# Moving most of the first graph convolution's matmuls into the last blocks of the edge stage

**Profile.** How to read it: one execution, slowest core, us unless ns; L and a number is a source line. 1 busy time by engine, 2 the same in 40 slices (tenths; PEclk the granted TensorE clock), 3 DMA queues, 4 the chain that set the end, 5 groups by cost and what they waited for, 6 DMA issues and landing times.

```text
span 892.0 us, 17900 instructions
## 1 busy us (share of the span) xinstructions
PE 706.9 (79%) x4407; PEld 440.3 (49%) x4407; DVE 476.6 (53%) x2220; ACT 282.0 (32%) x537; POOL 415.7 (47%) x428
## 2 busy tenths in 40 slices
PE   0468777878787878788656666799999999999993
PEld 0245555555555555555444444545555555545552
DVE  6755888888888888888533333100411241151135
ACT  2122444444444444445422222300021021111116
POOL 6776777777777777777777777000000000000000
PEclk9995789798979797979976778799999999999997
DMA  8311111111111112112221122200000000000022
GB/s 218 95 55 52 56 52 55 55 57 55 56 56 56 56 56 59 56 56 62 60 59 58 56 59 59 82 1 0 0 1 0 0 1 0 0 0 1 0 75 75
DMA packets 30673, 41.20 MB, mean 46 GB/s; under 512 B 9650, under 2 KB 21866, under 8 KB 30514
## 3 DMA queue, kind: packets, MB, share of 16 engines
q0 software_dynamic: 13712, 27.62, 10.9%
q1 hardware_dynamic: 15196, 11.09, 4.2%
q10 hardware_dynamic: 1734, 2.14, 0.9%
HBM read 35.74 MB, written 5.06 MB: 46 GB/s over the span
## 4 chain that ended last, share of the span: by engine, by line
PE 53%; DVE 15%; POOL 13%; issue 11%; ACT 2%; DVEq 2%; DMA 2%; ACTq 0%; POOLq 0%
PE acc L1603 22%; PE acc L1516 11%; POOL R L933 10%; PE acc L1636 6%; DVE R L1263 5%; PE pst L1439 5%; DVE R L1261 4%; DVE R L1274 3%; PE acc L1487 3%; PE pst L1589 2%; POOL A L933 2%; DMA R<-scaled_rows,row_col 1%; PE pst L1441 1%; PE acc L1557 1%; DMA out_dram<-A 1%
## 5 line engine op out<-in xcount | busy, mean ns | idle before, releaser
L933 POOL DMA_INDIRECT R<-scaled_rows,row_col x399 | 390.5, 979 | 130.0 <-issue 116.1
L1516 PE MATMUL acc<-R 128*128 128x384 f16 (+13 forms) x1402 | 197.8, 301 | 63.8 <-DMA R<-scaled_rows,row_col 50.7
L1603 PE MATMUL acc<-A,Yhl 128*128 (+1 forms) x1036 | 198.4, 352 | 1.0 <-DVE Yhl L810 1.0
L1261 DVE TENSOR_SCALAR R<-iota,lo_col 128x128 f16<-128x128 f16 x625 | 167.4, 281 | 37.8 <-PE acc L1487 31.4
L1516 PEld LDWEIGHTS acc<-R 128*128 128x128 f16 x1402 | 119.9, 112 | 120.4 <-DVE R L1274 40.0
L1263 DVE TENSOR_SCALAR R<-iota,key_col 128x125 f16<-128x125 f16 x625 | 171.6, 290 | 0.0
L1487 PE MATMUL acc<-R 128*128 128x125 f16 x625 | 106.4, 241 | 57.4 <-DVE R L1263 32.7
L1603 PEld LDWEIGHTS acc<-A,Yhl 128*128 (+1 forms) x1036 | 101.3, 98 | 93.2 <-issue 1.2
L1274 DVE TENSOR_SCALAR R<-iota,rel_col 128x384 f16<-128x384 f16 x416 | 113.6, 324 | 47.0 <-PE acc L1516 46.8
L1487 PEld LDWEIGHTS acc<-R 128*128 128x128 f16 x625 | 57.1, 102 | 110.2 <-DVE R L1263 95.8
L1063 ACT ACTIVATE A<-acc 128x500 f32 (+2 forms) x157 | 88.4, 584 | 62.5 <-PE acc L1487 60.8
(11 more groups left out here) (180 smaller groups left out, 467.4 us busy)
## 6 DMA issues: line engine op xcount, KB each, us to landing
R<-scaled_rows,row_col POOLq DMA_INDIRECT x399
x_rows<-U SPq DMA_DIRECT2D x25, 64.0 KB
R<-degree_roots SPq DMA_DIRECT2D x1, 1600.0 KB, 6.2
U<-in_x_dram SPq DMA_DIRECT2D x24, 64.0 KB
out_dram<-A SPq DMA_DIRECT2D x6, 256.0 KB, 2.8
A<-in_x_dram ACTq DMA_DIRECT2D x2, 420.0 KB, 4.7
scaled_rows<-A SPq DMA_DIRECT2D x2, 420.0 KB
A<-in_x_dram ACTq DMA_DIRECT2D x2, 360.0 KB, 6.4
```

The costliest lines, as they stand in the source:

```text
L933: pool.indirect_dma_start(out=where[:, i, :], out_offset=None, in_=rows[:, :], in_offset=bass.IndirectOffsetOnAxis(ap=index, axis=0)).then ...
L1261: nc.vector.tensor_scalar(aoh[:, t % AHS, 0:P], iota16[:, 0:P], lo_col[:, bass.ds(c, 1)], None, ALU.is_equal)
L1516: v = nc.tensor.matmul(acc[:, h % 2, (c0 - HALF * h) * T:(c1 - HALF * h) * T], rows[:, i, part * F:(part + 1) * F], oh[:, i % OHS, (c0 - b ...
L1603: nc.tensor.matmul(acc[:, c, 0:CH], lhs, rhs, start=(isinstance(s, int) and half == 0), stop=False)
```

**Timings so far.**

| | before |
|---|---|
| median of 3 runs | 894.17 us (893.26 to 895.79) |
| the profiled execution | 893.9 us, span 892.0 us |
| TensorE matmul, busy | 706.9 us (79%) |
| TensorE weight load, busy | 440.3 us (49%) |
| VectorE, busy | 476.6 us (53%) |
| ScalarE, busy | 282.0 us (32%) |
| GpSimd, busy | 415.7 us (47%) |
| TensorE's granted clock, mean | 0.883 of full speed |

**Computes.**

```
x = layernorm(x + elu(segment_sum(x[src] @ W_w[etype], dst) + x @ W_res + b_res))
A = D^-1/2 (adjacency + I) D^-1/2
h = relu(batch_norm(A @ (x @ W1) + b1))
h = relu(batch_norm(A @ (h @ W2) + b2))
h = relu(A @ (h @ W3) + b3)
h = A @ (h @ W3) + b3
out = layernorm(x + h)
```

**Modification.** Five chunks of the first convolution now accumulate while blocks 18 to 24 are still being worked on. After an edge batch TensorE takes one source block's ten matmuls (five chunks, two halves); there are three source blocks in block 18, four in each of blocks 19 to 22, two in block 23, one in block 24, and two between the steps of the last chain. A sixth chunk (24 source blocks) and eight source blocks of the seventh fill the last block's chain. After the chain each of the six has its last source block left, and the seventh has 17. The five chunks lie in PSUM banks 2 to 6; so the late blocks' small products move to the bank `pst` and the steps that share it wait for its readers. The diagonal is added to `A` in block 18 alone, and the last block's `x` rows get a buffer of their own.

```diff
+EREST = E - (KT - 1) * P
+EARLY = 5
+DONE = 3 + 4 * (NB - 4 - A1)
+assert DONE + 3 == NB - 3
...
-            return BATCH[:2] if last else BATCH
+            return [(0, B_ENDS + 1), (B_ENDS + 1, LASTT)] if last else BATCH
...
-            with rounds(A1 + 1, NB - 1) as j:
+            body(A1 + 1, 0)
+            with rounds(A1 + 2, NB - 2) as j:
                 body(j, 0)
+            body(NB - 2, 0)
...
+        def is_late(j, na):
+            return na == 0 and (not isinstance(j, int) or j > A1)
+
+        def turned(late):
+
+            return pst[:, 2, :] if late else acc[:, 4, 0:F]
+
+        def y_of(late):
+            return pst[:, 3, :] if late else acc[:, 5, 0:F]
+
+        def bank_of(c, q):
+            return (c + 2) % NCH if q == 0 else c
+
+        ORDER = [*range(EARLY), NCH - 1, NCH - 2]
...
+                def all_loops(q):
+
+                    for s in range(NB * q // 3, NB * (q + 1) // 3):
+                        v = add_loops(s, min(P, DW - P * s))
+                    v.then_inc(k_id, 1)
...
+                if is_at(j, A1 + 1):
+                    dve.wait_ge(k_av, NEV + 2)
+                    all_loops(0)
...
-                if not isinstance(j, int) and na == 0:
-                    dve.wait_ge(k_av, NEV + 2)
-                    for k in range(4):
-                        add_loops((j - A1 - 1) * 4 + k)
...
+            def residual_turn(m, late):
+                if is_at(m, NB - 1):
+                    pe.wait_ge(k_xe, 16)
+                    pe.wait_ge(k_z, m)
+                else:
+                    pe.wait_ge(k_ldm, 16 * m + 16)
+                if late:
+                    pe.wait_ge(k_yl, m - is_at(m, NB - 1))
+                nc.tensor.transpose(pst[:, 0, :], x_end if is_at(m, NB - 1) else xs1, ident).then_inc(k_rt, 1)
...
+            def embed(m, late):
                 pe.wait_ge(k_zs, 2 * m + 2 - is_at(m, NB - 1))
                 if not isinstance(m, int) or m:
                     pe.wait_ge(k_z, m)
                 pe.wait_ge(k_rh, m + 1)
+                if late:
+                    pe.wait_ge(k_hbx, m)
...
+            def finish_turn(m, late):
                 pe.wait_ge(k_ob, m + 1)
-                nc.tensor.transpose(acc[:, 4, 0:F], ob1, ident).then_inc(k_tx, 1)
-
-            def finish_y(m):
+                if late:
+                    pe.wait_ge(k_rh, m + (1 if is_at(m, NB - 1) else 2))
+                    pe.wait_ge(k_yl, m + 1)
+                nc.tensor.transpose(turned(late), ob1, ident).then_inc(k_tx, 1)
+
+            def finish_y(m, late):
                 pe.wait_ge(k_hbx, m + 1)
                 pe.wait_ge(k_yl, m + 1)
-                nc.tensor.matmul(acc[:, 5, 0:F], hb1, Wc[:, 0, :], start=True, stop=True).then_inc(k_y, 1)
+                if late:
+                    pe.wait_ge(k_z, m + (1 if is_at(m, NB - 1) else 2))
+                    pe.wait_ge(k_rh, NB if isinstance(m, int) and m >= NB - 3 else m + 2)
+                nc.tensor.matmul(y_of(late), hb1, Wc[:, 0, :], start=True, stop=True).then_inc(k_y, 1)
...
+            def early_chunks(s):
+
+                for half in range(2):
+                    for c in range(EARLY):
+                        if isinstance(s, int):
+                            lhs, rhs = Yhl[:, s, half * F:(half + 1) * F], A[:, s, c * CH:(c + 1) * CH]
+                        else:
+                            lhs = Yhl[:, bass.ds(s, 1), half * F:(half + 1) * F].rearrange("p a f -> p (a f)")
+                            rhs = A[:, bass.ds(s, 1), c * CH:(c + 1) * CH].rearrange("p a f -> p (a f)")
+                        nc.tensor.matmul(acc[:, bank_of(c, 0), 0:CH], lhs, rhs, start=False, stop=False,
+                                         skip_group_check=True)
...
+            def late_chunk(c, blocks):
+
+                for s in blocks:
+                    for half in range(2):
+                        nc.tensor.matmul(acc[:, bank_of(c, 0), 0:CH], Yhl[:, s, half * F:(half + 1) * F],
+                                         A[:, s, c * CH:(c + 1) * CH], start=(s == 0 and half == 0), stop=False,
+                                         skip_group_check=True)
...
+                def source(q):
+
+                    if is_at(j, A1 + 1):
+                        s = q - 1
+                        if q == 0:
+                            pe.wait_ge(k_av, NEV + 2)
+                            for c in range(EARLY):
+                                clear(bank_of(c, 0))
+                            return
+                    elif not isinstance(j, int):
+                        s = (j - A1 - 2) * 4 + 3 + q
+                    else:
+                        s = DONE + q + 2 * (j - NB + 2)
+                    if is_at(j, A1 + 1):
+                        pe.wait_ge(k_id, 1)
+                    else:
+                        pe.wait_ge(k_id, 3)
+                    early_chunks(s)
...
                 if not first:
-                    residual_turn(j - 1)
+                    residual_turn(j - 1, late)
                 groups(0)
                 edges(0)
+                if late and not last:
+                    source(0)
                 if is_at(j, A0):
                     degree_columns()
                 if older:
-                    finish_turn(j - 2)
+                    finish_turn(j - 2, late)
                 groups(1)
                 if not first:
-                    embed(j - 1)
+                    embed(j - 1, late)
+                if last:
+                    source(0)
+                    residual_turn(j, True)
+                    late_chunk(NCH - 1, range(0, 4))
+                    finish_y(j - 2, late)
                 edges(1)
-                if older:
-                    finish_y(j - 2)
+                if late and not last:
+                    source(1)
+                if older and not last:
+                    finish_y(j - 2, late)
                 groups(2)
                 if not last:
                     edges(2)
+                if late and (not isinstance(j, int) or j == A1 + 1):
+                    source(2)
                 groups(3)
                 if not last:
                     edges(3)
+                if late and (not isinstance(j, int) or j == A1 + 1):
+                    source(3)
                 if first:
                     group_columns()
                 if is_at(j, 1):
@@ -1545,28 +1652,20 @@
                     nc.tensor.matmul(acc[:, 4, 0:3 * F], ones[:], wtmp, start=True, stop=True).then_inc(k_wp, 1)
                     degrees()
...
-            residual_turn(NB - 1)
-            embed(NB - 1)
-            finish_turn(NB - 2)
-
-
-
-            def begin_last_chunk(blocks):
-                for s in blocks:
-                    for half in range(2):
-                        nc.tensor.matmul(acc[:, NCH - 1, 0:CH], Yhl[:, s, half * F:(half + 1) * F],
-                                         A[:, s, (NCH - 1) * CH:DW], start=(s == 0 and half == 0), stop=False)
-            pe.wait_ge(k_av, NEV + 2)
-            pe.wait_ge(k_yl, NB - 1)
-            begin_last_chunk(range(0, 6))
-            finish_y(NB - 2)
-            begin_last_chunk(range(6, 12))
-            finish_turn(NB - 1)
-            begin_last_chunk(range(12, S2))
-            finish_y(NB - 1)
-
-
-            pe.wait_ge(k_id, 1)
+            late_chunk(NCH - 1, range(4, 8))
+            finish_turn(NB - 2, True)
+            late_chunk(NCH - 1, range(8, 10))
+            embed(NB - 1, True)
+            late_chunk(NCH - 1, range(10, 16))
+            finish_y(NB - 2, True)
+            late_chunk(NCH - 1, range(16, NB - 2))
+            early_chunks(NB - 3)
+            late_chunk(NCH - 2, range(0, 4))
+            finish_turn(NB - 1, True)
+            late_chunk(NCH - 2, range(4, 8))
+            finish_y(NB - 1, True)
+            early_chunks(NB - 2)
+            late_chunk(NCH - 1, [NB - 2])
             pe.wait_ge(k_yl, NB + 1)
...
-                        for c in range(NCH - (q == 0)):
+                        for c in range(NCH):
...
-                    if q:
-                        pe.wait_ge(k_jf, NJ * q)
+                if q == 0:
+                    for c in ORDER[:-1]:
+                        finish_chunk(c, [NB - 1], bank=bank_of(c, 0))
+                    finish_chunk(NCH - 2, range(8, NB), bank=bank_of(NCH - 2, 0))
+                elif q < 3:
+                    pe.wait_ge(k_jf, NJ * q)
                     with pe.Fori(0, NCH) as c:
                         finish_chunk(c, range(S2, NB))
```

More of the change, by code:

```diff
@@ L178, in build @@
         w1t, w2t, w3t, w4t, xs1, hbr, ob1, hb1 = (u(a) for a in range(8))
-        dis_rows = w4t
+        dis_rows = x_end = w4t
         R = sb("R", [P, 2 * NPAD], F32)
@@ L858, in build @@
         k_id = sem("k_id")
+        k_xz = sem("k_xz")
+        k_xe = sem("k_xe")
         k_js = sem("k_js")
@@ L906, in batches @@
         def batches(last):
-            return BATCH[:2] if last else BATCH
```

(79 more changed lines are left out.)

14 lines of the change are left out of this document (4 added, 10 removed).

**Estimate beforehand.** GpSimd's gathers were taken to set the pace in blocks 18 to 23, TensorE alone in the convolution behind; -49.8 + 1 + 3 + 1 = about -45 us gave 850 us, range 842 to 864.

**Effect.** Run time went down by 5.8%.

| | before | after |
|---|---|---|
| median | 894.98 us (four runs, 893.26 to 903.91) | 845.34 us (four runs, 837.34 to 849.83) |
| ratio after to before | | 0.9417, 95% interval 0.9321 to 0.9512 |
| the profiled execution | 893.9 us, span 892.0 us | 837.34 us, span 835.4 us |
| granted clock, mean | 0.883 | 0.92 |

The medians are 49.6 and 51.5 us apart.

The account below looks back on a forecast made before the run.

Parts of the forecast that it names:

- The removal: First convolution behind the edge stage: 46 matmuls left of 308, 8.7 us in place of 58.5 us, 49.8 us saved.
- The gather stage: Blocks 18 to 23: up to 40 matmuls, 7.6 us, fit 8.9 us of waits a block; 1 us more allowed in all.
- The clock: Blocks 18 to 23: TensorE's clock rises from 0.77 to 1.00, old work shrinks from 13.6 to about 10.5 us a block.
- the strongest way to slower: Clock stays low, 0.34 us a matmul; blocks, last chain and shared-bank waits lose all, about 901 us; slower had chance 0.03.
- The last chain: From 554 us: 94 convolution matmuls replace 42, 9.9 us more; with new shared-bank waits, 3 us longer.
- VectorE at the end: After the last chain: VectorE finds six chunks ready at once, 1 us more.
- The sum: Whole kernel: -49.8 + 1 + 3 + 1 = about -45 us, giving 850 us.

**Why the prediction was right, and which of its terms were not.**

**The main cause.** The first convolution's matmuls stood alone behind the edge stage: in the trace before, 308 of them ran without a gap from 583.38 us, 0.19 us each, and with the batch norm's statistics the stretch took 59.83 us. In the trace after 46 are left and the same stretch takes 10.12 us. These 49.7 us are the gain; the medians are 49.6 us apart (894.98 and 845.34 us), and 51.5 us in a second measurement (895.44 and 843.99 us). With the 240 matmuls of the five early chunks (those that accumulate during blocks 18 to 24) put behind the last block's chain the kernel lost 41.5 us of these 51.5 us, with the 64 that fill the chain put behind it 7.5 us: together 49.0 us, nearly all of it.

**The removal, predicted at 49.8 us.** Right: 46 matmuls took 8.72 us, the price of 0.19 us each taken from the 252 in the trace before. The 240 matmuls in one run behind the chain took 45.40 us, 189.2 ns each. The Trainium skill, page "TensorE: Matmul & The Clock Gate", section "Back-to-back issue gap", has N / 2.4 + 2.5 ns as the gap of a single warm matmul of N columns, which would be an estimate of 189.2 ns for 448 columns; the trace agrees. For a sustained stream of weight loads and matmuls the same section of the Trainium skill has about 131 ns at 512 columns; these 240 were such a stream and took 189.2 ns at 448 columns, so there the trace does not agree, and the measurement decides.

**The gather stage, predicted at 1 us more.** Right within what the executions differ by. The argument was that GpSimd sets the pace at 21.3 us a block, that TensorE waits some 8.9 us of it, and that 40 matmuls of 0.19 us fit. From the first gather of block 18 to the last it took 137.40 us before, 137.13 and 138.21 us after, while TensorE's waits for gathered rows fell from 47.6 to 15.4 us. Over blocks 19 to 23 the 300 matmuls of the edges (count, then busy us and mean ns, then TensorE's idle time before them in us and what ended it) were, before and after:

```profile
L1516 PE MATMUL acc<-R 128*128 128x224 f16 (+9 forms) x300 | 47.0, 323 | 41.1 <-DMA R<-scaled_rows,row_col 41.1
L1592 PE MATMUL acc<-R 128*128 128x224 f16 (+9 forms) x300 | 34.5, 264 | 14.1 <-DMA R<-scaled_rows,row_col 14.1
```

The 196 early matmuls in this stretch are 37 us at 0.19 us each; the waits lost 27.0 us and the edge matmuls 12.5 us of busy time at the higher clock. The kernel before, with 240 matmuls added behind the edge batches of blocks 18 to 23 whose sums are thrown away, took 0.9985 of its time (0.9954 to 1.0017), so the room was there, free. It has an end: with ten further matmuls behind each source block TensorE no longer waited for rows, GpSimd waited 12.6 us for TensorE instead, and the kernel took 18.7 us longer.

**The clock, predicted to rise from 0.77 to 1.00.** Right in kind: over blocks 19 to 23 it was 0.74 with TensorE busy 65.6 of 106.7 us, and 0.95 and 0.97 in the two executions after, with 90.2 and 88.4 of 106.6 and 106.9 us. Such a mean is time split between the two levels, 1.2 and 2.4 GHz: the same 16 matmuls of a block product took 3.75 us at a granted clock of 0.50 and 2.02 us at 1.00. The fuller stretch had the higher clock, 626 matmuls against 430. The same page of the Trainium skill, section "What's actually happening", says that the clock gate follows how busy the array has lately been; the trace agrees, with the shares just given. The old work did shrink: old and new together came to 18.0 us a block, as forecast (18 to 19 us). So the strongest way to slower, in which the clock stays low and a matmul costs 0.34 us, did not come about. But the clock is not the gain: in the kernel before with the added matmuls it rose to 0.94 just the same, and the time did not move. Whether the early matmuls would have fitted at the lower clock no run shows; at 0.34 us each, 40 of them would be 13.7 us a block against 8.9 us of waits.

**The last chain, predicted 3 us longer.** This term was mis-sized. From the start of the last gather to its end the chain took 28.18 us before, 25.54 us in one execution after and 28.49 us in the other, 2.6 us shorter to 0.3 us longer. I had set 9.9 us of additional matmuls (94 in place of 42) against 6 us of gaps and 4 us back from the faster clock, which leaves nothing, and put 3 us on top for the new waits on the shared bank `pst`. What TensorE waited for in this stretch, before (total us, times, longest):

```profile
PE pst L1431 <- DMA U<-in_x_dram: 2.2, 1, 2.2
PE pst L1439 <- ACT U L1026: 2.0, 1, 2.0
PE acc L1603 <- DVE Yhl L810: 1.0, 1, 1.0
PE acc L1445 <- DVE U L1197: 0.8, 1, 0.8
```

and in both executions after:

```profile
PE pst L1497 <- DVE U L1225: 1.4, 1, 1.4
```

So the gaps shrank from 6.0 to 1.4 us, and none of what is left is a wait on the shared bank: L1497 waits for VectorE's normalised block, as L1445 did before. The 3 us were not there; only just ahead of the last gather block 23's `embed` waited 0.9 and 0.8 us until ScalarE had copied out of that bank. TensorE's busy time rose by 2.0 us in one execution (22.14 to 24.15 us) and by 5.0 us in the other (27.10 us), not by 9.9 us. The granted clock of the stretch was 1.00 and 0.94 instead of 0.78, and some 4 us came back from it as forecast: the last block's `embed` took 3.75 us for 16 matmuls before and 1.78 us after, and twelve convolution matmuls 4.12 us before and 2.38 us after, 3.7 us together. The filling was not free: with 64 of its matmuls (12.1 us) put behind it the chain was 5.2 us shorter than in the second execution, without the other 30 (5.7 us) 4.2 us shorter.

Two parts of the change had no term in the forecast. The last block's `x` rows have their own buffer, and the wait of 2.2 us for them is gone. The last block's gathers come in batches of 3 and 5 instead of 5 and 3, so the chain leaves the gathers two gathers, 2.5 us, earlier: counted from the landing of the rows that it waited for (554.0 us before, 549.2 and 554.3 us after), it took 29.4 us before and 29.4 and 32.2 us after. By this cut it is 0 to 2.8 us longer and what comes ahead of it 1.7 to 2.9 us shorter; gathers and chain together, forecast 4 us longer, came out 2.9 us shorter in one execution and 1.1 us longer in the other by either cut. No run tests the buffer or the batches alone.

**VectorE at the end, predicted at 1 us more.** This term was wrong, it was nothing. I took six chunks ready at once for a delay. But the seventh chunk's 34 matmuls run meanwhile, and the six need 1.3 us each (0.67 us for the evacuation, 0.63 us for the statistics). The evacuations of the kernel after, duration ns as minimum, median and maximum, and their first and last start:

```profile
L814 DVE SCALAR_TENSOR_TENSOR R<-acc,scl,R x7: 667/668/686, 579.1 to 587.3; 128x448 f32<-128x448 f32 x7
```

The last one starts at 587.32 us, 0.03 us after the last matmul.

**The sum.** Forecast -45 us and 850 us, measured -49.6 us and 845.34 us. The two terms that were too dear, 3 and 1 us, are most of the difference. That the medians differ by just the 49.7 us of the removal is partly luck: all other stretches together were 6.8 us shorter in the first profiled execution (56.5 us shorter than the one before in all, of which 1.9 us had come before block 18 and 2.0 us after the first convolution, in stretches that the change leaves alone) and 1.8 us longer in the second.

**What to carry to other kernels.**

Where an engine stands alone at the end of a stage and waits, in the stage before, for another that sets the pace, move into those waits whatever has its inputs ready; how much fits is the wait time left in that stage at the clock that the fuller engine will have, here, over five blocks, 196 matmuls of 0.19 us, 37 us, went in where 41.1 us of waits stood, and 14.1 us of waits were left, since the older work took less time at the higher clock. Beyond that room matmuls cost again (18.7 us for 210 more in the gather stage and 10 in the chain), and the cost may show only in the next stage. A chain of short steps on several engines can be filled as well, but there a part of the filling (here 5.2 of 12.1 us in one execution) lengthens it.

**What the runs showed of the hardware that was not expected.**

- More work ran in the same time, at a higher clock: 196 matmuls more in 106.6 us, the granted clock 0.95 instead of 0.74. The higher clock by itself was worth nothing measurable (0.9985 of the time) in the gather stage, where GpSimd's gathers set the pace.
- The same block product of 16 matmuls took 2.02 us in one execution and 3.75 us in another of the same kernel, at a granted clock of 1.00 and 0.50. In the second TensorE had waited 3.0 us for rows before the clock fell, in the first 1.9 us at most just ahead of them. The last chain, at 1.00 and 0.94 in the mean, took 25.54 and 28.49 us.
